# Graph network, count matrix: one-hots for eight chunks per instruction, with GpSimd taking the differences

## The edit

A loop turn now has 8 pairs, in two groups of four (eight chunks). Per group, VectorE makes the eight right one-hots with one comparison of 128x2400 bf16 elements against a place table held four times side by side. GpSimd subtracts the eight nodes' low bits from the places (128x1024); ScalarE squares all eight at once, in place, and turns them over at once. There are two slots for the differences, the left and the right one-hots, and eight PSUM banks. TensorE reads the right one-hots at a step of four elements.

```diff
@@ -33,7 +33,8 @@
 CR = 7
 NC = P * CR
 WP = 12
-UB = 12
+UB = 8
+GB = 4
 TB = -(-(-(-E // P)) // (2 * UB))
 GC = 4
 GS = 6
@@ -260,7 +261,7 @@
 
 
 
-    RH, LH = 3, 3
+    SB = 2 * GB
     KW = NT * WP
     MID = KW // 2
     with ExitStack() as ctx:
@@ -273,17 +274,21 @@
         starts = sb("starts", [P, NC], I32)
         src_tile = sb("src_tile", [P, NC], I32)
         src_low = sb("src_low", [P, NC], I32)
-        key = sb("key", [P, NC])
+        key_low = sb("key_low", [P, 2 * NC])
+        key, low = key_low[:, 0:NC], key_low[:, NC:2 * NC]
         pair_rel = dst_rows[:, :, :].rearrange("p g e -> p (g e)").bitcast(F32)
-        low = sb("low", [P, NC])
         iota_b = sb("iota_b", [P, KW], BF16)
         one = sb("one", [P, 1])
-        right = sb("right", [P, RH, 2, KW], BF16)
-        square = sb("square", [P, 3, 2, P], BF16)
-        left = sb("left", [P, LH, 2, P], BF16)
-        share = ps("share", 4)
-        flag_bank, = ps("flag_bank", 1)
+        iota_wide = sb("iota_wide", [P, KW, 4], BF16)
+        left = sb("left", [P, 2, SB, P], BF16)
+        share = ps("share", 2 * GB)
+        flag_bank = share[2 * GB - 1]
         flat = sb("flat", [P, 3, NC], I32)
+        right = (flat[:, :, :].rearrange("p a n -> p (a n)").bitcast(BF16)[:, 0:2 * GB * 2 * KW]
+                 .rearrange("p (g h n c) -> p g h n c", g=2, h=2, c=4))
+        square = key_low[:, :].bitcast(BF16)[:, 0:2 * SB * P].rearrange("p (g s n) -> p g s n", g=2, s=SB)
+        key_b = src_cols[:, :].bitcast(BF16)[:, 0:NC]
+        low_b = src_cols[:, :].bitcast(BF16)[:, NC:2 * NC]
         test = sb("test", [P, 2, NC], BF16)
         iota_i = test[:, 0, 0:2 * KW].bitcast(I32)
         worst = sb("worst", [P, 4])
@@ -297,16 +302,12 @@
         worst_row = src_low[0:1, 0:P].bitcast(F32)
         place = iota_b[:, MID:MID + P]
 
-        def by_vector(q):
-
-            return q.slot(3) == 2
-
         cols = counts[:, 0:NT * NA].rearrange("p (t n) -> p t n", n=NA)
 
         rows_in, cols_in, starts_out, starts_in = sem("rows_in"), sem("cols_in"), sem("starts_out"), sem("starts_in")
         consts, start_ready, keys_ready = sem("consts"), sem("start_ready"), sem("keys_ready")
         right_ready, mm_done, column_sums = sem("right_ready"), sem("mm_done"), sem("column_sums")
-        squares_ready, left_ready = sem("squares_ready"), sem("left_ready")
+        diff_ready, squares_ready, left_ready = sem("diff_ready"), sem("squares_ready"), sem("left_ready")
         dve_steps, pool_steps = sem("dve_steps"), sem("pool_steps")
         flat_in, worst_ready, flag_done = sem("flat_in"), sem("worst_ready"), sem("flag_done")
         bases_in, rel_ready, rel_out = sem("bases_in"), sem("rel_ready"), sem("rel_out")
@@ -337,6 +338,7 @@
             chain = Chain(pool, pool_steps)
             chain.step(nc.gpsimd.iota(iota_i[:, :], [[1, KW]], base=-MID, channel_multiplier=0))
             chain.step(nc.gpsimd.tensor_copy(iota_b[:, :], iota_i[:, :]))
+            chain.step(nc.gpsimd.tensor_copy(iota_wide[:, :, :], iota_b[:, :].unsqueeze(2).to_broadcast([P, KW, 4])))
             chain.step(nc.gpsimd.memset(one[:, :], 1.0))
             chain.step(nc.gpsimd.memset(v.ident[:, :], 0.0))
             nc.gpsimd.affine_select(out=v.ident[:, :], in_=v.ident[:, :], compare_op=ALU.not_equal, fill=1.0,
@@ -347,6 +349,20 @@
             chain.step(nc.gpsimd.tensor_copy(v.iota[:, :], v.iota[:, :].bitcast(I32)))
             chain.step(nc.gpsimd.iota(v.lane[:, :].bitcast(I32), [[1, 1]], base=0, channel_multiplier=1))
             chain.step(nc.gpsimd.tensor_copy(v.lane[:, :], v.lane[:, :].bitcast(I32)))
+            pool.wait_ge(keys_ready, 1)
+
+            def differences(g):
+                (g - 1).count(pool, left_ready)
+                nc.gpsimd.tensor_tensor(square[:, g.slot(), :, :], place.unsqueeze(1).to_broadcast([P, SB, P]),
+                                        low_b[:, bass.ds(g.value(SB), SB)].unsqueeze(2).to_broadcast([P, SB, P]),
+                                        ALU.subtract).then_inc(diff_ready, 1)
+
+            for j in range(UB // GB):
+                differences(Num(j))
+            with pool.Fori(0, TB - 1) as k:
+                for j in range(UB // GB):
+                    differences(Num(UB // GB + j, k, UB // GB))
+            differences(Num(UB // GB * TB))
 
         @block.vector
         def _(dve):
@@ -379,7 +395,8 @@
             for n in range(2):
                 chain.step(nc.vector.tensor_tensor(pairs[0][:, :, n:n + 1], pairs[1][:, :, n:n + 1], pairs[2][:, :, 0:1], ALU.subtract))
             chain.step(nc.vector.scalar_tensor_tensor(key[:, :], src_tile[:, :], float(WP), pair_rel[:, :], ALU.mult, ALU.add))
-            nc.vector.tensor_scalar(key[:, :], key[:, :], float(-MID), None, ALU.add).then_inc(keys_ready, 1)
+            chain.step(nc.vector.tensor_copy(low_b, low[:, :]))
+            nc.vector.tensor_scalar(key_b, key[:, :], float(-MID), None, ALU.add).then_inc(keys_ready, 1)
             dve.wait_ge(keys_ready, 1)
             dve.wait_ge(consts, 1)
 
@@ -405,61 +422,55 @@
             chain.step(nc.vector.tensor_reduce(worst[0:1, 0:1], worst_row[:, :], AX.X, ALU.max))
             chain.step(nc.vector.tensor_tensor(v.odd[:, :], worst[0:1, 0:1], gap_flag[:, 0:1], ALU.max))
 
-            def right_sides(q):
-
-
-                if by_vector(q):
-                    nc.vector.tensor_scalar(left[:, q.slot(LH), 1, :], place, low[:, bass.ds(q.value(2) + 1, 1)], None, ALU.is_equal)
-                for n in range(2):
-                    nc.vector.tensor_scalar(right[:, q.slot(RH), n, :], iota_b[:, :], key[:, bass.ds(q.value(2) + n, 1)], None,
-                                            ALU.is_equal).then_inc(right_ready, 1)
-
-            right_sides(Num(0))
-            right_sides(Num(1))
+            def sides(g):
+
+                keys = key_b[:, bass.ds(g.value(2 * GB), 2 * GB)].rearrange("p (h c) -> p h c", c=4)
+                nc.vector.tensor_tensor(right[:, g.slot(), :, :, :], iota_wide[:, :, :].unsqueeze(1).to_broadcast([P, 2, KW, 4]),
+                                        keys.unsqueeze(2).to_broadcast([P, 2, KW, 4]), ALU.is_equal).then_inc(right_ready, 1)
+
+            sides(Num(0))
             with dve.Fori(0, TB) as k:
                 _, first = nc.values_load_multi_w_load_instructions(
                     starts[0:1, bass.ds(k * (2 * UB), 2 * UB)], engines=(ENG.DVE,), min_val=0, max_val=NA - WP,
                     skip_runtime_bounds_check_because="bounded above by the min, below by the node numbers")
-                for j in range(UB):
-                    q = Num(j, k, UB)
-                    right_sides(q + 2)
-                    (q + 1).count(dve, mm_done)
-                    (q + 1).count(dve, column_sums)
-                    window = cols[:, :, bass.ds(first[2 * j], WP)]
-                    nc.vector.tensor_tensor(window, share[j % 4][:, 0:KW].rearrange("p (t w) -> p t w", w=WP), window,
-                                            ALU.add).then_inc(column_sums, 1)
+                for j in range(UB // GB):
+                    sides(Num(j + 1, k, UB // GB))
+                    for i in range(GB * j, GB * j + GB):
+                        q = Num(i, k, UB)
+                        (q + 1).count(dve, mm_done)
+                        (q + 1).count(dve, column_sums)
+                        window = cols[:, :, bass.ds(first[2 * i], WP)]
+                        nc.vector.tensor_tensor(window, share[i][:, 0:KW].rearrange("p (t w) -> p t w", w=WP), window,
+                                                ALU.add).then_inc(column_sums, 1)
 
         @block.scalar
         def _(act):
             act.wait_ge(consts, 1)
             act.wait_ge(keys_ready, 1)
 
-            def squares(q):
-
-                (q - 2).count(act, left_ready)
-                sides = 1 if by_vector(q) else 2
-                for n in range(sides):
-                    nc.scalar.activation(square[:, q.slot(3), n, :], place, ACT.Square, bias=low[:, bass.ds(q.value(2) + n, 1)],
-                                         scale=-1.0).then_inc(squares_ready, 2 // sides)
-
-            def one_hot(q):
-
-                act.wait_ge(squares_ready, q.value(2) + 2)
-                (q - (LH - 1)).count(act, mm_done)
-                sides = 1 if by_vector(q) else 2
-                nc.scalar.activation(left[:, q.slot(LH), 0:sides, :], square[:, q.slot(3), 0:sides, :], ACT.Relu, bias=one[:, :],
+            def squares(g):
+
+                (g + 1).count(act, diff_ready)
+                nc.scalar.activation(square[:, g.slot(), :, :], square[:, g.slot(), :, :], ACT.Square).then_inc(squares_ready, 1)
+
+            def one_hot(g):
+
+                (g + 1).count(act, squares_ready)
+                if g.c > 1:
+                    act.wait_ge(mm_done, (g - 1).value(GB))
+                nc.scalar.activation(left[:, g.slot(), :, :], square[:, g.slot(), :, :], ACT.Relu, bias=one[:, :],
```

(31 more changed lines are left out.)

## What the kernel has to compute

```python
src = concatenate([_s, _d, arange(3125)]); dst = concatenate([_d, _s, arange(3125)])
_o = argsort(dst, stable=True); src, dst = src[_o], dst[_o]
agg = jax.ops.segment_sum(x[src], dst, num_segments=3125)
cnt = jax.ops.segment_sum(ones, dst, num_segments=3125)
```

## The kernel as it stood

| | us |
|---|---|
| median of 3 runs | 2445.61 (2443.47 to 2445.82) |
| the profiled execution, its own time | 2446.31 |
| its span in the trace | 2443.9 |
| first build matmul starts | 44.4 |
| last build matmul starts | 447.9 |
| busy from 60 to 440 us (380 us): VectorE | 327.6 |
| the same, ScalarE | 333.7 |
| the same, PE | 259.8 |
| the same, GpSimd | 0.0 |

### Its profile

One profiled execution on the slowest core, in us unless ns is written; L12 is line 12 of the kernel. 1 busy time (PEld: TensorE's weight loads), 2 busy tenths in 40 slices (PEclk: granted clock), 3 DMA queues, 4 the chain that ended last, 5 costly groups with the idle time before them and its releaser, 6 DMA issues. The chain is left out here.

```text
span 2443.9 us, 49651 instructions
## 1 busy us (share of the span) xinstructions
PE 1718.9 (70%) x10854; PEld 1125.7 (46%) x10854; DVE 1422.6 (58%) x4461; ACT 1041.0 (43%) x3014; POOL 1035.6 (42%) x1355
## 2 busy tenths in 40 slices
PE   1666666479988799999888466656665666655664
PEld 0111111146644465666555355555555555555553
DVE  8888888543345465333355455555555555555554
ACT  3888888433345443222111133333333333333334
POOL 3000000232234343101011577777777777777773
PEclk9999999999999899999999677777778777787776
DMA  1000000110011121111122544444444444444441
GB/s 72 0 0 0 0 0 0 32 40 25 26 42 43 42 57 49 28 33 28 35 75 82 164 124 137 138 136 136 136 137 137 136 135 135 137 136 133 135 132 53
DMA packets 148866, 188.67 MB, mean 77 GB/s; under 512 B 25795, under 2 KB 117316, under 8 KB 148804
## 3 DMA queue, kind: packets, MB, share of 16 engines
q0 software_dynamic: 38784, 105.96, 15.1%
q1 hardware_dynamic: 110020, 82.00, 10.6%
HBM read 162.82 MB, written 25.04 MB: 77 GB/s over the span
## 5 line engine op out<-in xcount | busy, mean ns | idle before, releaser
L1201 POOL DMA_INDIRECT counts<-keys_values,a_index x808 | 797.0, 986 | 249.9 <-issue 224.2
L759 PE MATMUL z_bank<-y_parts,counts 128*128 128x384 bf16 x3750 | 676.1, 329 | 5.5 <-issue 5.5
L1290 PE MATMUL acc_bank<-counts 128*128 128x136 f32 x1616 | 333.7, 367 | 393.8 <-DVE counts L1404 357.4
L1290 PEld LDWEIGHTS acc_bank<-counts 128*128 128x128 f32 x1616 | 281.0, 254 | 434.6 <-DVE counts L1404 393.5
L759 PEld LDWEIGHTS z_bank<-y_parts,counts 128*128 (+1 forms) x3750 | 369.6, 99 | 239.5 <-issue 18.1
L1396 DVE TENSOR_TENSOR counts<-aq_bank,counts 128x512 f32<-128x512 f32 x202 | 139.7, 692 | 403.4 <-DMA counts<-keys_values,a_index 382.0
L476 PE MATMUL share_build<-right_build,left_build 128*128 128x300 bf16 x816 | 276.8, 443 | 128.7 <-DVE right_build L414 98.0
L1232 ACT ACTIVATE counts<-a_clipped 128x32 f32<-128x32 f32 x202 | 46.3, 229 | 662.7 <-DVE a_clipped L1409 662.7
L1271 PE MATMUL aq_bank<-counts 128*128 128x128 bf16 x2424 | 239.2, 270 | 17.9 <-DMA a_beta<-in_L_gnn_beta 15.6
L442 ACT ACTIVATE square_build<-iota_b_build,low_build 128x128 bf16<-128x128 bf16 x682 | 237.9, 386 | 2.2
L1271 PEld LDWEIGHTS aq_bank<-counts 128*128 128x128 bf16 x2424 | 216.8, 127 | 31.7 <-issue 18.1
(11 more groups left out here) (155 smaller groups left out, 2079.0 us busy)
## 6 DMA issues: line engine op xcount, KB each, us to landing
counts<-group_rel_rows SPq DMA_DIRECT2D x34, 768.0 KB
counts<-keys_values,a_index POOLq DMA_INDIRECT x808
self_term<-s_out SPq DMA_DIRECT2D x150, 64.0 KB, 1.6
s_in<-self_term SPq DMA_DIRECT2D x150, 64.0 KB, 1.8
residual<-x_in SPq DMA_DIRECT2D x75, 64.0 KB, 1.6
counts<-query_parts SPq DMA_DIRECT2D x34, 96.0 KB
x_in<-in_x SPq DMA_DIRECT2D x50, 64.0 KB, 1.7
x_in<-residual SPq DMA_DIRECT2D x50, 64.0 KB, 1.8
```

The costliest lines, as they stand in the source:

```text
L759: ins = nc.tensor.matmul(z_bank[k.slot()][:, 0:YW], lhs, y3[(p - 1) % 2][:, s, :], start=s == 0, stop=s == NT - 1)
L1201: nc.gpsimd.indirect_dma_start(rows_kv[:, j, c, :], None, v.kv, bass.IndirectOffsetOnAxis(index[:, j, c:c + 1], 0)).then_inc(gathered[j], 16)
L1290: ins = nc.tensor.matmul(acc_bank[ga.slot()][:, 0:TW], pick[:, s2.slot(3), c, :], msg[:, s2.slot(3), c, :], start=j == 2 and c == 0, stop= ...
```

## Timing with the edit

Run time went up by 2.1%.

The changed kernel takes 2497.76 us (2496.05 to 2501.83, 8 runs), the kernel before 2446.47 us in the same runs: a ratio of 1.0213, 95% interval 1.0202 to 1.0225, or 51.3 us more. The profiled execution has a span of 2496.0 us against 2443.9.

What follows compares the result with a forecast made beforehand. The ring of GpSimd and ScalarE was to bound the build: 2.35 us difference, 2.1 square and one-hot, 0.2 semaphores make 4.65 a group. 102 groups take about 475 us, 70 more than now: 2515 us, range 2450 to 2595.

Steps and rivals of the forecast that it cites:

- the kernel becomes slower, by about 70 us: Whole kernel: 102 groups of the build loop take about 475 us, 70 more than now; chance of slower 0.87.
- the ring: Left side of the build loop: GpSimd's difference, ScalarE's square and one-hot run serially, 4.65 us a group with semaphores.
- outside the loop: Behind the build: nothing changes there; no cost ahead of the loop was named either.
- the two slots overlap nothing: Build loop: ScalarE's square of g+2 stands before the one-hot of g+1, so the period is GpSimd + square + one-hot.
- VectorE needs 4.0 to 4.2 us a group: Build loop: a VectorE turn of two groups costs 7.9 to 8.4 us, in all 403 to 428, against about 405 before.
- The comparison: VectorE, once per group: one comparison of 2,400 bf16 elements, estimated at 1.4 us (1.7 in proportion).
- the loads: VectorE, each turn of the build loop: loading the start registers takes 1.1 to 1.6 us.
- The four additions: VectorE, per group: four additions of 0.473 us back to back, each waiting for the one before; group about 3.4 us.
- GpSimd and VectorE's wide comparison may slow each other: Build loop: if they do, the period grows towards 5.5 us a group, to 2600 us in all.

## Review

### Why the prediction was right in its time and wrong in its cause

The main cause of the measured 51.3 us is the order of VectorE's work: four additions now follow each other without anything between them, and each waits until the one before has finished. They start 0.67 us apart; before, with two comparisons between two additions, an addition held VectorE for 0.38 us. VectorE's rows of the kernel before:

```profile
201.27 0.50 DVE L414 TENSOR_SCALAR right_build<-iota_b_build,key_build 128x300 bf16<-128x300 bf16 x2
201.68 0.47 DVE L429 TENSOR_TENSOR counts<-share_build,counts 128x300 f32 x1
202.06 0.50 DVE L414 TENSOR_SCALAR right_build<-iota_b_build,key_build 128x300 bf16<-128x300 bf16 x2
```

With the additions freed of that wait (writing to spare places, so that nothing is summed) and a third slot for the differences, the kernel took 2401.1 us, 47 us less than the kernel before; with the third slot alone it took 2506.4 us. The 105.3 us between the two are what the wait costs on balance. Of a turn of 8.81 us, 1.74 go because the additions move closer and 1.25 because VectorE no longer idles for the register loads, while the wide comparison, which now meets GpSimd's differences, gives 1.05 back; 6.86 us are left. No kernel that keeps the sums was freed of the wait, so these 47 us are not yet a gain that can be had.

- **That the kernel becomes slower, by about 70 us (2515).** It became 51.3 us slower (2497.8), within the range of 2450 to 2595 us. That it came so close is luck. The engine that binds was another, its period of 4.39 us a group happens to lie near the 4.65 forecast for the ring, and some 10 us outside the loop, which the forecast put at nothing, filled a part of the gap.
- **That the ring (GpSimd's difference, ScalarE's square, ScalarE's one-hot) sets the period, at 4.65 us a group.** This step failed. The period is 4.39 us (half a turn of 8.77), and it is VectorE's. The ring kept the same period in the changed kernel, although ScalarE waited for TensorE only once (4.3 us): GpSimd's collisions with the comparison (2.10 us on average instead of 1.89) fill the difference to the 4.20 us that the ring took when the additions no longer waited. A third slot for the differences, which breaks the ring, left the turn at 8.81 us; with GpSimd's part given back to ScalarE the turn was 8.78 us and the kernel took 2489.9 us, 41.8 above the kernel before. Once all left one-hots were made, VectorE's next step still took 3.71 us, as before it.
- **That the two slots overlap nothing, so that the three instructions add up.** This was right. When only the additions were freed of their wait (2476.2 us), TensorE waited for the one-hots and the period was 4.20 us: GpSimd 1.89, square and one-hot 2.09 together, the rest hand-overs. What was mis-sized is GpSimd: 2.35 us forecast, 1.89 alone, 2.10 on average with collisions.
- **That VectorE needs 4.0 to 4.2 us a group, and hardly gains by itself.** This is the term that decided, and it was mis-sized. A group without the register loads was put at 3.4 us; it is 3.72. The comparison was right (1.4 forecast, 1.416 measured), the loads were right (1.25 us a turn). The four additions were put at about 2 us although the wait for the one before was named; they hold VectorE for 2.39 us. With 4.39 us VectorE passes the ring's 4.20, and the binding engine is the other one.
- **That GpSimd and VectorE's wide comparison may slow each other.** In the loop of the changed kernel only GpSimd paid (2.29 instead of 1.89 us where a comparison had started first), off the critical path. The cost came where it wasn't looked for, in VectorE's tests ahead of the loop: three instructions took 1.6 us longer each, 4.7 of the 6.4 us by which the first matmul started later. In the loop VectorE pays as soon as its additions no longer wait: with the third slot its comparison then took 1.98 us instead of 1.45.

The account of VectorE's time a pair, from starts in the two traces: register loads 0.13 us before and 0.16 after (1.61 / 12, 1.25 / 8); right one-hots 0.42 and 0.33 (1.33 / 4); left one-hots 0.05 and none; additions 0.38 and 0.60 (2.39 / 4). By 408 pairs, before rounding, that is +9, -36, -22 and +89 us, +40 in all, beside a loop that is 41.5 us longer. The wide comparison and the left one-hots taken away gave 58 us, and the additions took 89 back.

### What to carry to other kernels

Gathering small instructions into one large one also takes away what stood between the others: before batching, look which short instructions hid a wait of the same engine on itself, and price a dependent sequence by its start-to-start time, not by the duration of one. When two engines' periods come out within 10 to 16 per cent of each other (4.65 and 4.0 to 4.2 here), either may bind, and the cheap test is to relieve each by itself and then both. Work that is moved to GpSimd should be kept from running beside VectorE's wide instructions: here it made comparisons of two inputs take 2.77 us instead of 1.41, and one instruction of a single tensor input 2.20 instead of 0.63.

### What the runs showed of the hardware that was not expected

- **One of the two waits the other out.** A wide comparison of VectorE (two inputs in SBUF) that started 0.39 us after a difference of GpSimd took 2.77 us instead of 1.41: the difference ended at 204.29, the comparison at 205.56, 1.27 us later, as if it had begun just before that end. Where the comparison had started first, GpSimd's difference took 2.29 instead of 1.89 us and the comparison kept its 1.41. The Trainium skill, "GPSIMD Engine Reference", section "Specifications", says that GpSimd shares its SBUF interfaces with VectorE and contends with VectorE instructions that have two SBUF inputs; the trace agrees, and shows that the later one waits nearly to the end of the earlier. With a third slot for the differences, a test of VectorE with one tensor input (TENSOR_SCALAR, 128x896) was held too, 2.20 us instead of 0.63, while five differences ran back to back.
- **A wait for the instruction before is not free.** Additions that each wait for the semaphore of the one before started 0.67 us apart, and 0.38 apart without. The Trainium skill, "VectorE: DVE Perf Modes", section "The DRAIN you can't avoid", measured eight copies with and without a semaphore after each at the same time, 13.88 us, and says that the semaphore costs nothing extra there; for these additions from PSUM, which wait on it, the trace differs, by 0.29 us each.
- **The idle time of the register loads went with the wait.** With the wait between additions VectorE stood idle 62.8 us at the heads of its 51 turns; without it 0.7 us, with the same loads. Whether VectorE then loads its registers ahead of its work is not shown by itself.
- **TensorE's clock made no difference here.** The granted clock in the build was 1.00 (2.4 GHz) in the profile of the changed kernel and 0.50 (1.2 GHz) in that of the kernel with the third slot, and the turn was 8.77 and 8.81 us. In the second profile the clock was 1.00 from 40 to 60 us, with TensorE busy 5.0 us of the 20, and 0.52 from 60 to 80 us. The runs of the changed kernel with a mean clock of 0.77 to 0.78 took 2497.3 to 2500.3 us, those with 0.87 to 0.89 took 2496.1 to 2501.8. The two rows by stretch, 60 to 440 us, of the first and then of the second (busy us of PE, PEld, DVE, ACT, POOL, then the clock):

```profile
60.00:440.00 380.00, 197.10 (x688) 75.94 (x688) 273.53 (x432) 181.88 (x174) 179.33 (x87) 1.00 0.00 0
```

```profile
60.00:440.00 380.00, 196.21 (x686) 75.95 (x687) 274.89 (x429) 178.38 (x171) 213.09 (x86) 0.50 0.00 0
```
